# An adaLN transformer block: modulation weights in bf16 through one pair of buffers, attention weights loaded first

## The diff under test

The three modulation groups now share one path: each f32 chunk is loaded into `swmF`, cast by VectorE into `swmB` (bf16), and multiplied from there, with bf16 values of silu(c). Group 0 and group 2 are loaded by ScalarE's queue and group 1 by SyncE's, all through the same two f32 buffers. `wload(0)` and `wload(1)` stand ahead of the layernorm in the list; as GpSimd has no modulation loads any more, only the two small loads of `rel` and `oh` are ahead of them in its queue.

```diff
-            swm = sb1("swm", [128, 2, 2048], F32R)
-            swm0 = sb1("swm0", [128, 2, 2048], F32)
-            scsil0 = sb1("scsil0", [128, 8], F32)
+            swmB = sb1("swmB", [128, 2, 2048], BF16)
+            swmF = sb1("swmF", [128, 2, 2048], F32)
+            scsilb = sb1("scsilb", [128, 8], BF16)
...
-            sq.add("vector", lambda e: e.tensor_copy(scsil0[:], ssil[:]),
-                   reads=["sil"], writes=["csil0"])
+            sq.add("vector", lambda e: e.tensor_copy(scsilb[:], ssil[:]),
+                   reads=["sil"], writes=["csilb"])
...
             def mod_group(jg):
-                qe = ("scalar", "gpsimd", "gpsimd")[jg]
-                tile = swm0 if jg == 0 else swm
-                col = scsil0 if jg == 0 else scsil
-                ctag = "csil0" if jg == 0 else "csil"
-                wtag = "swm0" if jg == 0 else "swmr"
+                qe = ("scalar", "sync", "scalar")[jg]
                 for c in range(NCH):
                     p = (NCH * jg + c) % 2
-                    sq.add(qe, lambda e, jg=jg, c=c, p=p, tile=tile: e.dma_start(
-                        out=tile[:, p, :],
+                    sq.add(qe, lambda e, jg=jg, c=c, p=p: e.dma_start(
+                        out=swmF[:, p, :],
                         in_=wm[128 * c:128 * (c + 1), 2048 * jg:2048 * (jg + 1)]),
-                        writes=[f"{wtag}:{p}"], dma=True)
+                        writes=[f"swmF:{p}"], dma=True)
+                    sq.add("vector", lambda e, p=p: e.tensor_copy(
+                        swmB[:, p, :], swmF[:, p, :]),
+                        reads=[f"swmF:{p}"], writes=[f"swmB:{p}"])
                     for sl in range(4):
-                        sq.add("tensor", lambda e, c=c, sl=sl, p=p, tile=tile,
-                               col=col: e.matmul(
+                        sq.add("tensor", lambda e, c=c, sl=sl, p=p: e.matmul(
                             p_mod[:, 512 * sl:512 * (sl + 1)],
-                            col[:, c:c + 1],
-                            tile[:, p, 512 * sl:512 * (sl + 1)],
+                            scsilb[:, c:c + 1],
+                            swmB[:, p, 512 * sl:512 * (sl + 1)],
                             start=(c == 0), stop=(c == NCH - 1)),
-                            reads=[ctag, f"{wtag}:{p}"],
+                            reads=["csilb", f"swmB:{p}"],
                             writes=[f"p_mod:{sl}"])
...
+            wload(0)
+            wload(1)
+
             for t in range(NT):
                 ln_stats(t)
...
             mod_group(1)
             mod_group(2)
-            wload(0)
-            wload(1)
```

## The computation

```python
mod = (silu(c) @ wmod).reshape(8, 6, 1, -1)          # c: 8x1024, wmod: 1024x6144
sa, ca, ga, sb, cb, gb = (mod[:, i] for i in range(6))
ga, gb = clamp_gate(ga), clamp_gate(gb)              # sign * max(|g|, 0.25)
h = layernorm(x) * (1 + ca) + sa
x = x + ga * attention(h, Wq, Wk, Wv, Wo, rel_emb)   # causal, 16 heads of 64, T5 bias
h = layernorm(x) * (1 + cb) + sb
x = x + gb * ternary_ffn(h, packed_weight, scale)    # activations quantized to int8 steps
```

## Where the time went without the edit

| | before |
|---|---|
| time, median of 2 runs | 1388.0 us (1387.49 to 1388.51) |
| the profiled execution: its own time, span | 1390.65 us, 1388.9 us |
| spans of the 8 cores | 1375.9 to 1388.9 us |
| PE busy | 791.7 us (57%) |
| DVE busy | 544.6 us (39%) |
| ACT busy | 426.5 us (31%) |
| chain that ended last, share by engine | PE 42%, DVE 21%, DMA 21%, issue 10%, ACT 4% |
| DMA steps in it by tile | swv 4%, swk 3%, srep 3%, swm 3%, swq 2%, sx 2% |
| `swm` loads by GpSimd's queue | 16 of 1 MB, issued from 2.7 to 257.5 us |
| `swm` loads by ScalarE's queue | 8 of 1 MB, issued from 40.7 to 82.4 us |

### Profiler output for the unedited kernel

How to read it: one execution, slowest core, us unless ns; L and a number is a source line. 1 busy time by engine, 2 the same in 40 slices (tenths; PEclk the granted TensorE clock), 3 DMA queues, 4 the chain that set the end, 5 groups by cost and what they waited for, 6 DMA issues and landing times.

```text
span 1388.9 us, 16524 instructions; the slowest of 8 cores (1375.9 to 1388.9 us)
## 1 busy us (share of the span) xinstructions
PE 791.7 (57%) x3885; PEld 320.1 (23%) x3885; DVE 544.6 (39%) x1309; ACT 426.5 (31%) x849; POOL 134.3 (10%) x230
## 2 busy tenths in 40 slices
PE   0450543346088079787887879788768610111188
PEld 0000210014033034333333334332223200000033
DVE  0007730131024033334243433334258728555567
ACT  0001310101074064654636364564700010333300
POOL 0000000122211111111112110000000013000000
PEclk9975555565599589897888989898879855555589
DMA  9540047521131111111111010000000010000023
GB/s 295 174 123 0 1 114 210 151 43 14 18 58 14 26 13 13 29 11 27 13 25 14 8 29 7 17 2 16 1 16 1 0 30 0 1 0 1 0 91 151
DMA packets 47923, 61.12 MB, mean 44 GB/s; under 512 B 33389, under 2 KB 38573, under 8 KB 44760
## 3 DMA queue, kind: packets, MB, share of 16 engines
q0 software_dynamic: 31200, 25.20, 9.6%
q1 hardware_dynamic: 13102, 24.85, 5.7%
q10 hardware_dynamic: 3530, 10.02, 2.9%
HBM read 58.31 MB, written 10.14 MB: 49 GB/s over the span
## 4 chain that ended last, share of the span: by engine, by line
PE 42%; DVE 21%; DMA 21%; issue 10%; ACT 4%; DVEq 1%; ACTq 0%; SPq 0%; POOL 0%; POOLq 0%
PE p_o L730 14%; PE p_s L622 6%; PE p_s L691 6%; PE p_v L650 4%; DMA swv<-wv 4%; DMA swk<-wk 3%; DMA srep<-dtaus 3%; DMA swm<-wm 3%; PE p_f L948 3%; DMA swq<-wq 2%; DMA sx<-x 2%; PE p_mod L404 2%; DVE soT L600 2%; DVE stats6b L267 2%; DVE swf L873 2%
## 5 line engine op out<-in xcount | busy, mean ns | idle before, releaser
L706 ACT ACTIVATE sPt<-p_s 128x512 bf16<-128x512 f32 (+3 forms) x640 | 297.3, 535 | 307.9 <-PE p_s L691 305.9
L730 PE MATMUL p_o<-sPt,sv 128*65 128x512 bf16 (+3 forms) x640 | 229.7, 407 | 96.0 <-DVE soT L764 36.8
L661 DVE CAST sv<-p_v 128x128 bf16<-128x128 f32 x128 | 37.7, 294 | 313.4 <-PE p_v L656 312.2
L650 PE MATMUL p_v<-swv,shT 128*128 128x128 bf16 x1024 | 91.5, 241 | 72.6 <-DMA swv<-wv 72.6
L691 PE MATMUL p_s<-sqt,skt 64*128 64x512 bf16 (+3 forms) x640 | 125.3, 403 | 7.1 <-DVE skt L629 7.1
L924 PE MATMUL p_tr<-sid,sy 128*128 128x128 bf16 x128 | 24.8, 271 | 180.3 <-DVE sy L919 161.1
L730 PEld LDWEIGHTS p_o<-sPt,sv 128*65 128x65 bf16 x640 | 66.1, 117 | 221.5 <-issue 212.4
L404 PE MATMUL p_mod<-swm,scsil 128*1 128x512 f32 x128 | 65.7, 668 | 66.0 <-DMA swm<-wm 55.7
L650 PEld LDWEIGHTS p_v<-swv,shT 128*128 128x128 bf16 x1024 | 76.2, 108 | 88.9 <-issue 80.4
L714 DVE TENSOR_TENSOR sPt<-sPt,sE 128x240 bf16<-128x240 bf16 (+1 forms) x256 | 60.8, 265 | 40.0 <-ACT sPt L706 36.5
L793 PE MATMUL p_s<-swo,soT 128*128 128x512 bf16 x256 | 62.4, 388 | 23.8 <-DVE soT L600 15.3
(11 more groups left out here) (102 smaller groups left out, 796.4 us busy)
## 6 DMA issues: line engine op xcount, KB each, us to landing
swm<-wm POOLq DMA_DIRECT2D x16, 1024.0 KB, 6.9
sx<-x SPq DMA_DIRECT2D x16, 512.0 KB
swm<-wm ACTq DMA_DIRECT2D x8, 1024.0 KB
out<-sx SPq DMA_DIRECT2D x16, 512.0 KB
srbt<-dsumB SPq DMA_DIRECT2D x16, 256.0 KB
swq<-wq POOLq DMA_DIRECT2D x64, 32.0 KB, 2.1
swk<-wk POOLq DMA_DIRECT2D x64, 32.0 KB, 2.1
swv<-wv POOLq DMA_DIRECT2D x64, 32.0 KB, 2.1
```

The costliest lines, as they stand in the source:

```text
L650: pv=pv: e.matmul(pv[:], shT[:, c, 128 * t:128 * (t + 1)], swv[:, wb, c, :], start=(c == 0), stop=False),
L661: sq.add("vector", lambda e, t=t, vb=vb, pv=pv: e.tensor_copy(sv4[:, vb, t, :, 0:64], pv[:].rearrange("p (g c) -> p g c", c=64)), reads=[p ...
L706: hb=hb: e.activation(sPt[:, sl, hb, qoff:512], pb[:, qoff:512], AF.Exp, bias=EXPB, scale=F1),
L730: sl=sl, nkt=nkt, vb=vb: e.matmul(p_o2[hb][:, qoff:512], sv[:, vb, kt, 65 * hb:65 * hb + 65], sPt[:, sl, hb, qoff:512], start=(kt == 0), s ...
```

## Timing with the edit

The kernel now needs 5.5% less time.

The changed kernel took 1312.8 us (median of 11 runs, 1309.42 to 1316.18) against 1388.61 us for the kernel before (median of 10), a ratio of 0.9449 with a 95% interval of 0.9429 to 0.9468. It is 75.8 us faster; 45 us were forecast.

The account below looks back on a forecast made before the run. Where the change acts, the prediction took transfers, not an engine, to bound the kernel. From 1388 us it subtracted 41.6 us of waits for V weights and 4 us at the barrier: about 1343 us, range 1325 to 1366 us.

Parts of the forecast that it names:

- The main cause: V projection: weight loads late behind modulation loads in GpSimd's queue; issuing them first removes 41.6 us of TensorE waits.
- the sum of the waits: V projections of head pairs 0 and 1, after the barrier: waits of 10.7 and 30.9 us both go, 41.6 us.
- the prediction's own sum: Whole kernel: 1388 us less 41.6 us of waits and 4 us at the barrier, about 1343 us.
- The barrier, forecast 4 us earlier: End of the modulation chain, at 295.2 us before: gains and losses in the chain net about 4 us earlier.
- the opening without the two loads of group 1: Opening, where x arrives until 36.6 us: two 1 MB loads leave it, an estimated 5 us gained.
- Group 0: Modulation chain: buffers freed by a cast of about 1.4 us, not after matmuls of 5.7 us; some 10 us earlier.
- Group 2 without its prefetch: Modulation chain after the srep copies: eight transfers stand there instead of six, each with a cast; 11 us lost.
- The case made for no gain: Early weight loads crawl, group 2 moves the barrier 25 us later; some 15 us left, 1373 us; chance within 2%: 0.14.

## Looking back

### Why the prediction was wrong

**The main cause, which the prediction had.** The kernel became faster because the attention weights no longer come late: before, their loads stood behind modulation loads in GpSimd's queue, and TensorE waited 72.6 us for V weights; after, it doesn't wait for them at all. When only the two weight loads were put ahead in the kernel before, with the modulation in its old form and on its old queues, it took 1313.7 us, ratio 0.9426 (0.9376 to 0.9477), as much as the whole change (1312.8 us, 0.9449). When the weight loads were listed late again in the changed kernel, the time stayed (one run, 1318.2 us beside 1394.1): with the modulation loads on other queues there was nothing left to stand behind.

**The step that failed: the sum of the waits, 41.6 us where 72.6 us went.** The prediction took the wait of 10.7 us for the V weights of pair 0 and that of 30.9 us for those of pair 1 for all that the late loads cost. A third wait of 31.0 us, for pair 2's V weights, stood at 484 us, beyond the stretch of the timeline that was read, while the page's line of the V projection gave the sum for the whole kernel, 72.6 us. The queue was still behind there: the loads of the output weights and of pair 2 stood behind the late ones, and it first idled for TensorE at 611 us. That was tested by moving the output weights behind pair 2's loads in the kernel before. The 31.0 us went, the stretch of pair 1 took 78.3 us and not 111.1, but 20.6 us came up one pair later, and the kernel gained 11 us only (ratio 0.9919, 0.9895 to 0.9942). The changed kernel issues the last of these loads at 234 us, and the whole 72.6 us go.

**A gain not foreseen: 7 us of clock.** Before, the V projection of pair 0 came behind the wait of 10.7 us and took 18.9 us. Now it follows the K projection at once and takes 11.7 us. The profile's windows over that projection show the granted clock, the number ahead of the DMA share, at 0.50 before, the 1.2 GHz level, and at 1.00 after, the 2.4 GHz level; first before, then after:

```profile
322.20:341.10 18.90, 18.90 (x146) 13.90 (x148) 4.42 (x15) 0.00 (x0) 4.22 (x8) 0.50 0.12 12
```

```profile
313.30:325.00 11.70, 11.51 (x147) 8.70 (x147) 5.14 (x17) 0.00 (x0) 2.11 (x4) 1.00 0.16 17
```

So on the slowest cores: 72.6 us of waits, plus 7.2 us of clock, less 2.3 us by which the barrier opens later, is 77.5 us; the spans differ by 76.1 us. With 72.6 in place of 41.6 us the prediction's own sum gives 1311 us (1388 - 72.6 - 4), close to the 1312.8 us measured. That closeness is in part luck: the sum lacks the 7.2 us of clock, and it counts 4 us for a barrier that opened 2.3 us later on these cores.

**The barrier, forecast 4 us earlier, shows no gain** (291.7 us before, 292.3 us after, median of the cores). Term by term: the opening without the two loads of group 1 gave 5.2 us (forecast 5). Group 0, whose buffers are freed by a cast of 1.2 us, gave 5.7 us (forecast 10): its loads still take 7 to 11 us a pair in the chain that ended last, against 1.2 us for the cast. With the chunks in f32 and no cast, in the changed kernel, the group took 52.6 us and not 43.2, which fits buffers that come free later. Group 2 without its prefetch lost 7.7 us (forecast 11). And ScalarE's srep copies took 3.9 us longer, which was not foreseen. The loads of the output weights now fall into that stretch, but that they cause it was not tried. All of these terms are from one execution of each kernel. With the weight loads listed late again, which changes no engine's order, the changed kernel opened the barrier at 300.3 us; so terms of a few us are not resolved, and neither is whether the barrier moved by 4 us.

**The case made for no gain** was that early weight loads would crawl among the traffic of the opening. They did: the first eight took from 2.7 to 49 us, nearly 6 us each against 2.6. It cost nothing, as the last was issued at 178 us and the first was needed at 297 us.

### What to carry to other kernels

When transfers are late, sum the waits of their consumer over the whole span, and follow the queue on to the first moment at which it idles; every load issued until then may come late. In a queue that one engine issues in order, put small loads with a distant deadline ahead of large loads that are paced by a consumer: here a move of two calls, in the kernel before and with nothing else changed, was worth 5.7% (1313.7 us). When an edit only swaps the order within a backlog, expect the wait to reappear at whatever is now last.

### What the runs showed of the hardware

A load of 32 KB by GpSimd's queue landed in 2.1 us (median) and one of 256 KB in 3.7 us, so eight times the bytes cost less than twice the time. By these two figures some 1.9 us of the 2.1 do not depend on the size (an estimate), and in a chain of small loads, each waiting for the one before, they are paid for every load. (These are medians: in the opening of the changed kernel, beside the loads of x and of the modulation weights, the first eight loads of 32 KB took nearly 6 us each.) The Trainium skill, "DMA: Bandwidth & Descriptors", section "Anatomy of one DMA — SWDGE (gpsimd) path", puts a fixed cost of about 2 us on such a transfer, mostly for confirming that the last byte has landed. The trace agrees with the size (2.1 us); no run here shows what it consists of.

An f32 matmul of 512 columns shows as two rows of the profile: with the modulation chunks in f32, 96 of them made 192 rows and 103.5 us, against 96 rows and 44.6 us in bf16. These sums mix stretches of different granted clock. At 1.00, the 2.4 GHz level, four f32 matmuls (eight rows) took 3.59 us, and 32 bf16 matmuls of 512 columns, the K projection, took 7.07 us: 0.90 us against 0.22 us for one, four times as long. First a chunk in f32, in the changed kernel without its bf16 copies, then the K projection in the changed kernel:

```profile
260.53 3.59 PE L398 MATMUL p_mod<-swmF,scsilb 128*1 128x512 f32 x8 [1.84 <-DMA swmF<-wm]
```

```profile
306.43 7.07 PE L621 MATMUL p_s<-shT,swk 128*128 128x512 bf16 x32
```

The Trainium skill, "FP8 and Floating Point Precision", section "TensorE Precision Notes", says that true f32 takes four passes. The trace agrees in time (0.90 us against 0.22 us at one clock), though it shows only two rows for each matmul. At about the lower level, 1.2 GHz, the two kinds of modulation matmuls are nearly as far apart: four in f32 took 6.53 us at a granted clock of 0.54 (the last chunk of group 0), and four in bf16 took 1.87 us at 0.50 (the last chunk of group 2), 3.5 times.
